# A graph layer with routed experts on one core: row scatters later, weights and rows loaded apart, and a reordered last part

### Which function is being tuned?

```python
def gnn(v, edge_weight, epsilon, w1, b1, g1, beta1, w2, b2, g2, beta2, src, dst):
    msgs = v[src] * edge_weight[:, None]
    agg = jax.ops.segment_sum(msgs, dst, num_segments=v.shape[0])   # 6250 x 256
    h = agg + epsilon * v
    h = relu(layer_norm(h @ w1.T + b1, g1, beta1))                  # 256 -> 512
    return relu(layer_norm(h @ w2.T + b2, g2, beta2))               # 512 -> 256

def ffn(x, Wr, br, ln_g, ln_b, W1, b1, W2, b2):                     # 8 experts, top 2
    probs = softmax(x @ Wr + br)
    top_p, top_idx = jax.lax.top_k(probs, 2)
    weights = top_p / top_p.sum(axis=-1, keepdims=True)
    xe = norm(x)[None] * ln_g[:, None, :] + ln_b[:, None, :]
    h = gelu(einsum('end,edh->enh', xe, W1) + b1[:, None, :])       # 256 -> 1024
    y = einsum('enh,ehd->end', h, W2) + b2[:, None, :]              # 1024 -> 256
    # out[token] = sum over its two experts of weight * y[expert, token]

x = x + gnn(layernorm(x), ...)
x = x + ffn(layernorm(x), ...)
```

### What does the change do?

Six things change together.

- The row scatters of a pair move from beat +42 to +48 of the pair, and the first expert tile of a pair from +54 to +62 (`FIRST_MOE`).
- SyncE's loads of one expert tile are split: the weights at the tile's beat -14 (they wait only for the list), the rows at -6 (they wait for the scatters). Before, both stood at -14, rows first.
- At the last pair, all beats within the pair are multiplied by 0.8, its scatters stand together at +31, and its first tile at +44.
- The eight writes of 128 filler rows behind each queue's end, at the last pair, go from SyncE's queue to ScalarE's; a ninth filler write, of a fixed place, goes to the second pair.
- The last checkpoint but one lists four more tiles (90 instead of 86 in all), full or not: a slot without a full tile points at filler rows. The last checkpoint lists 19 slots as before, so there are 109 slots instead of 105, of which 102 run in any case, as before; seven instead of three stand in conditional blocks.
- The filler's row number is written early, and the number of tiles in use is counted from the tiles left.

```diff
-FIRST_MOE = 54
+FIRST_MOE = 62
+LAST_MOE = 44
 MOE_EVERY = 16.5
 TAIL_EVERY = 6
+LAST_PACE = 0.8
+MAYBE = 4
...
         self.MOE = (ROUTED * nodes + experts * (P - 1)) // P
-        self.SURE = self.MOE - 3
         done = [p[-1] + 1 for p in self.pairs]
         self.upto = [max(0, (ROUTED * n * P - experts * (P - 1)) // P) for n in done]
-        self.upto[-1] = self.MOE
+        final = self.MOE - self.upto[-2]
+        self.upto[-2] += MAYBE
+        self.upto[-1] = self.upto[-2] + final
+        self.SLOTS = self.upto[-1]
+        self.SURE = self.SLOTS - 3 - MAYBE
...
-                at = self.beat[q] + FIRST_MOE
+                at = self.beat[q] + (LAST_MOE if q == self.NQ - 1 else FIRST_MOE)
...
@@ SyncE
+                pace = LAST_PACE if q == NQ - 1 else 1
...
-                if q == NQ - 1:
-                    yield at + 37
-                    sp.wait_ge(s_ends, 1)
-                    for e in range(E):
-                        n = sp.value_load(ends[0:1, e:e + 1], min_val=0, max_val=E * CAP)
-                        sp.dma_start(queue[bass.ds(n, P), :], pad[:, :]).then_inc(s_pad_rows, 16)
+                if q == 1:
+                    yield at + pace * 27
+                    sp.wait_ge(s_ring, 1)
                     sp.dma_start(queue[E * CAP:E * CAP + P, :], pad[:, :]).then_inc(s_pad_rows, 16)
 
-            def load_slots(j):
+            def load_rows(j):
                 q = plan.pair_of[j]
-                sp.wait_ge(s_list, q + 1)
...
-                if q == NQ - 1:
-                    sp.wait_ge(s_pad_rows, 16 * (E + 1))
+                if q >= NQ - 2:
+                    sp.wait_ge(s_pad_rows, 16 if q == NQ - 2 else 16 * (E + 1))
                 if j >= X_RING:
                     sp.wait_ge(s_added, 16 * (j - X_RING + 1))
                 at = sp.value_load(row_list[0:1, j:j + 1], min_val=0, max_val=E * CAP)
                 sp.dma_start(x_in[:, j % X_RING, :], queue[bass.ds(at, P), :]).then_inc(s_xin[j % X_RING], 16)
+
+            def load_weights(j):
+                sp.wait_ge(s_list, plan.pair_of[j] + 1)
                 e = sp.value_load(expert_list[0:1, j:j + 1], min_val=0, max_val=E - 1)
...
-                load_slots(j)
+                load_weights(j)
+                yield plan.moe_beat[j] - 6
+                load_rows(j)
                 yield plan.moe_beat[j] + 3
                 load_bias(j)
...
@@ ScalarE, in pair(q), behind the Exp; all beats of pair(q) are now at + pace * ...
+                if q == NQ - 1:
+                    yield at + pace * 37
+                    act.wait_ge(s_ends, 1)
+                    for e in range(E):
+                        n = act.value_load(ends[0:1, e:e + 1], min_val=0, max_val=E * CAP)
+                        act.dma_start(queue[bass.ds(n, P), :], pad[:, :]).then_inc(s_pad_rows, 16)
...
@@ GpSimd
-                        yield at + 42 + 2 * i + c
+                        if q < NQ - 1 or i + c == 0:
+                            yield at + (48 if q < NQ - 1 else 31) + 2 * i + c
...
@@ VectorE; first_terms, and the list at the last checkpoint
+                dve.wait_ge(s_zero, 1)
+                dve.tensor_copy(pad[:, D:D + 1].bitcast(I32), token_no[:, NT:NT + 1])
...
+                if last:
+                    dve.tensor_reduce(total[:, 0:1], left[:, :], AX_X, ALU.add)
...
                 if last:
-                    chain(dve.tensor_reduce(total[:, 0:1], full[:, :], AX_X, ALU.add))
-                    chain(dve.tensor_copy(tiles_used[:, :], total[:, 0:1]))
+                    chain(dve.tensor_scalar(tiles_used[:, :], total[:, 0:1], float(j0), None, ALU.add))
```

More of the change, by code:

```diff
@@ L103, in gnn_moe @@
     plan = Plan(NODES, edges, E)
-    NT, ET, W, NQ, MOE = plan.NT, plan.ET, plan.W, plan.NQ, plan.MOE
+    NT, ET, W, NQ, SLOTS = plan.NT, plan.ET, plan.W, plan.NQ, plan.SLOTS
     NG = NT // GROUP
@@ L140, in gnn_moe @@
         views = []
-        for width in (P, P, P, P, 1, 1, W, W, E, E, E * E, E, MOE - plan.upto[-2]):
+        for width in (P, P, P, P, 1, 1, W, W, E, E, E * E, E, SLOTS - plan.upto[-2]):
             views.append(const[:, at:at + width])
@@ L195, in gnn_moe @@
         row_f, exp_f = sb("row_f", [P, NEW]), sb("exp_f", [P, NEW])
-        row_list, expert_list = sb("row_list", [P, MOE], I32), sb("expert_list", [P, MOE], I32)
+        row_list, expert_list = sb("row_list", [P, SLOTS], I32), sb("expert_list", [P, SLOTS], I32)
         ends, tiles_used = sb("ends", [P, E], I32), sb("tiles_used", [P, 1], I32)
@@ L304, in pair @@
                 if t + AGG < NT:
-                    yield at + 3
+                    yield at + pace * 3
                     n = min(m, NT - (t + AGG))
@@ L309, in pair @@
                     sp.dma_start(tiled(agg[:, s * D:(s + n) * D]), tile_rows(base, t + AGG, n)).then_inc(s_base[s // 2], 16)
-                yield at + 25
+                yield at + pace * 25
                 sp.wait_ge(s_x1, q + 1)
                 sp.dma_start(tile_rows(out, t, m), x_tile[:, 0:m, :]).then_inc(s_x1_stored, 16)
-                if q == NQ - 1:
-                    yield at + 37
-                    sp.wait_ge(s_ends, 1)
-                    for e in range(E):
-                        n = sp.value_load(ends[0:1, e:e + 1], min_val=0, max_val=E * CAP)
-                        sp.dma_start(queue[bass.ds(n, P), :], pad[:, :]).then_inc(s_pad_rows, 16)
+                if q == 1:
+                    yield at + pace * 27
+                    sp.wait_ge(s_ring, 1)
                     sp.dma_start(queue[E * CAP:E * CAP + P, :], pad[:, :]).then_inc(s_pad_rows, 16)
-            def load_slots(j):
+            def load_rows(j):
                 q = plan.pair_of[j]
-                sp.wait_ge(s_list, q + 1)
                 for r in range(2):
@@ L356, in _ @@
             weave([pair(q) for q in range(NQ)] + [tile_loads(j) for j in range(plan.SURE)], lambda n: None, ET)
-            for j in range(plan.SURE, MOE):
+            for j in range(plan.SURE, SLOTS):
                 more = sp.alloc_register(f"more_sp{j}")
                 sp.reg_mov(more, j)
-                with sp.If_lt(more, sp.value_load(tiles_used[0:1, 0:1], min_val=0, max_val=MOE)):
-                    load_slots(j)
+                with sp.If_lt(more, sp.value_load(tiles_used[0:1, 0:1], min_val=0, max_val=SLOTS)):
+                    load_weights(j)
+                    load_rows(j)
                     load_bias(j)
@@ L390, in pair @@
                 at, m = plan.beat[q], len(plan.pairs[q])
-                yield at + 1
+                pace = LAST_PACE if q == NQ - 1 else 1
+                yield at + pace * 1
                 act.wait_ge(s_h0t, q + 1)
                 nc.scalar.copy(h0t[:, 0:m * D], node[0][:, 0:m * D]).then_inc(s_h0c, 1)
-                yield at + 8
+                yield at + pace * 8
                 deviation(q, 0, m)
                 for half in range(2):
-                    yield at + 12 + half
+                    yield at + pace * (12 + half)
                     act.wait_ge(s_z1t, 2 * q + half + 1)
@@ L403, in pair @@
                     ins.then_inc(s_a1, 1)
-                yield at + 20
+                yield at + pace * 20
                 deviation(q, 1, m)
-                yield at + 22
+                yield at + pace * 22
                 deviation(q, 2, m)
-                yield at + 25
+                yield at + pace * 25
                 deviation(q, 3, m)
-                yield at + 27
+                yield at + pace * 27
                 act.wait_ge(s_yt, q + 1)
@@ L414, in pair @@
                 nc.scalar.copy(rows[:, q % 2, 1, 0:m, 0:D], rows[:, q % 2, 0, 0:m, 0:D]).then_inc(s_rows2, 1)
-                yield at + 31
+                yield at + pace * 31
                 act.wait_ge(s_shift, q + 1)
                 nc.scalar.activation(scores[:, 0:m * E], work[:, 0:m * E], ACT.Exp).then_inc(s_exp, 1)
+                if q == NQ - 1:
[4 more added lines that the diff above has]
+                        act.dma_start(queue[bass.ds(n, P), :], pad[:, :]).then_inc(s_pad_rows, 16)
             def scale_rows(j):
@@ L451, in _ @@
             weave([pair(q) for q in range(NQ)] + [tile_work(j) for j in range(plan.SURE)], lambda n: None, ET)
-            for j in range(plan.SURE, MOE):
+            for j in range(plan.SURE, SLOTS):
                 more = act.alloc_register(f"more_act{j}")
                 act.reg_mov(more, j)
-                with act.If_lt(more, act.value_load(tiles_used[0:1, 0:1], min_val=0, max_val=MOE)):
+                with act.If_lt(more, act.value_load(tiles_used[0:1, 0:1], min_val=0, max_val=SLOTS)):
                     scale_rows(j)
@@ L514, in _ @@
             pool.wait_ge(s_list, NQ)
-            for j in range(plan.SURE, MOE):
+            for j in range(plan.SURE, SLOTS):
                 more = pool.alloc_register(f"more_pool{j}")
                 pool.reg_mov(more, j)
-                with pool.If_lt(more, pool.value_load(tiles_used[0:1, 0:1], min_val=0, max_val=MOE)):
```

(43 more changed lines are left out.)

### Where does the old version spend its time?

The page is one execution under the profiler, slowest core; times in us unless marked ns, Lnnn a source line. Parts: engine busy times, 40 slices in busy tenths (PEclk is TensorE's granted clock), DMA queues, the critical chain, the costliest instruction groups (busy, mean ns, idle before and its releaser), DMA issues.

```text
span 2630.8 us, 35973 instructions
## 1 busy us (share of the span) xinstructions
PE 2042.6 (78%) x9604; PEld 1611.8 (61%) x9604; DVE 1241.4 (47%) x4406; ACT 651.9 (25%) x1519; POOL 1810.4 (69%) x1817
## 2 busy tenths in 40 slices
PE   1678877787877877877787887877877787887698
PEld 0334444566666766756566666766756666666687
DVE  6345446445445445536445445445535445455300
ACT  4001111223213212312223223312312223223443
POOL 1777777777777777777777777777777777775111
PEclk9677678889888988989888888988988889898799
DMA  8934343564555555554554555555554554555364
GB/s 296 328 117 118 112 147 111 172 178 134 174 180 146 170 167 167 149 163 128 173 176 138 173 177 154 161 169 167 149 163 128 171 181 133 172 169 158 115 201 101
DMA packets 205012, 426.58 MB, mean 162 GB/s; under 512 B 37200, under 2 KB 122960, under 8 KB 204816
## 3 DMA queue, kind: packets, MB, share of 16 engines
q0 software_dynamic: 96768, 237.72, 32.5%
q1 hardware_dynamic: 108048, 186.54, 21.5%
HBM read 377.21 MB, written 46.90 MB: 161 GB/s over the span
## 4 chain that ended last, share of the span: by engine, by line
POOL 38%; PE 23%; issue 21%; DMA 11%; DVE 3%; ACT 2%; ACTq 1%; SPq 0%; POOLq 0%; DVEq 0%
POOL gathered L485 32%; DMA gathered<-normed_nodes,src_sb 10%; PE window L550 7%; PE up L630 6%; PE down_bank L641 6%; POOL out L506 4%; POOL expert_queues L496 3%; PE node L591 2%; PE node L573 1%; DVE n_stats L816 0%; DMA w_all<-x 0%; ACT w_all L377 0%; DVE select L770 0%; ACT xt L426 0%; PE node L583 0%
## 5 line engine op out<-in xcount | busy, mean ns | idle before, releaser
L485 POOL DMA_INDIRECT gathered<-normed_nodes,src_sb x1612 | 1548.8, 961 | 544.0 <-issue 509.3
L550 PE MATMUL window<-gathered,select 128*128 128x256 f32 x3224 | 1029.4, 437 | 420.1 <-DMA gathered<-normed_nodes,src_sb 400.2
L550 PEld LDWEIGHTS window<-gathered,select 128*128 128x128 f32 x3224 | 617.8, 213 | 707.8 <-issue 494.5
L770 DVE TENSOR_SCALAR select<-const,rel_sb,wgt_sb 128x128 f32<-128x128 f32 x1612 | 540.7, 364 | 967.2 <-PE window L550 934.5
L630 PEld LDWEIGHTS up<-xt,w_now 128*128 128x128 f32 x3264 | 453.7, 219 | 50.1 <-ACT xt L426 37.2
L630 PE MATMUL up<-xt,w_now 128*128 128x128 f32 x3264 | 462.1, 303 | 22.8 <-ACT xt L426 19.3
L641 PE MATMUL down_bank<-w_all,hid_t 128*128 x1632 | 416.9, 402 | 5.3 <-DVE y_sb L968 3.3
L641 PEld LDWEIGHTS down_bank<-w_all,hid_t 128*128 128x128 f32 x1632 | 323.9, 202 | 65.5 <-issue 19.6
L506 POOL DMA_INDIRECT out<-y_sb,x_in x102 | 164.8, 1616 | 191.7 <-DVE y_sb L970 148.2
L426 ACT ACTIVATE xt<-xt_bank,small 128x128 f32<-128x128 f32 x204 | 82.4, 454 | 844.7 <-issue 478.4
L437 ACT ACTIVATE hid_t<-up,small 128x128 f32<-128x128 f32 x816 | 232.8, 371 | 185.8 <-PE up L630 177.7
(11 more groups left out here) (138 smaller groups left out, 1183.5 us busy)
## 6 DMA issues: line engine op xcount, KB each, us to landing
w_now<-expert_w SPq DMA_DIRECT2D x102, 1024.0 KB, 7.2
gathered<-normed_nodes,src_sb POOLq DMA_INDIRECT x1612, 2.8
x_in<-expert_queues SPq DMA_DIRECT2D x102, 129.0 KB, 3.0
bias<-expert_b SPq DMA_DIRECT2D x102, 128.0 KB, 7.0
w_all<-expert_w SPq DMA_DIRECT2D x8, 1024.0 KB, 16.5
w_all<-x SPq DMA_DIRECT2D x7, 896.0 KB, 11.7
normed_nodes<-w_all SPq DMA_DIRECT2D x7, 896.0 KB, 5.5
own_terms<-w_all SPq DMA_DIRECT2D x7, 896.0 KB, 12.5
```

The source lines that it names most:

```text
L485: pool.indirect_dma_start(gathered[:, n % RING, :], None, x_scratch, bass.IndirectOffsetOnAxis(ap=src_sb[:, n:n + 1], axis=0)).then_inc(s_ ...
L550: nc.tensor.matmul(window[i % 2][:, 0:D], select[:, n % SELS, :], gathered[:, n % RING, :], start=(n % WINDOW == 0), stop=(n + 1 == edge_s ...
L770: dve.tensor_scalar(select[:, n % SELS, :], iota, rel_sb[:, n:n + 1], wgt_sb[:, n:n + 1], ALU.is_equal, ALU.mult).then_inc(s_select, 1)
```

### How long did it take before?

| | before |
|---|---|
| median of 3 runs | 2627.83 us (2621.9 to 2641.39) |
| profiled execution, its own time | 2632.66 us |
| span of the profile | 2630.8 us |
| TensorE matmul (PE) busy | 2042.6 us, 78% |
| VectorE (DVE) busy | 1241.4 us, 47% |
| ScalarE (ACT) busy | 651.9 us, 25% |
| GpSimd (POOL) busy | 1810.4 us, 69% |
| mean DMA rate | 162 GB/s |

### Faster or slower?

Run time went down by 0.8%.

The changed kernel takes 2607.99 us (median of 7 runs, 2604.34 to 2609.77) against 2627.83 us: 0.992 of the time before, 95% interval 0.9901 to 0.994. That is 20 us less, where 53 were forecast.

A forecast was written before the change was run, and what follows sets the result against it. GpSimd's queue was taken to set the pace while the edges last, TensorE the end. From 2,628 us, 43 us off the gathers, 11 us off the end and 1 us added gave 2575 us, range 2550 to 2604.

The forecast's parts named there:

- The gathers: GpSimd's queue up to the last gather: scatters six steps later remove most of 51.9 us slot-number waits, 43 us off.
- The end: Behind the last pair, TensorE's: four more tiles (30 us) cover a 21.17 us hole; net 11 us off.
- the way to the other side: Fewer than 90 full tiles: real ones pushed into conditional part, perhaps 15 us each; about 2,635 us; 0.03 slower by over 1%.
- Inside the last pair: Fewer expert matmuls stand between the last pair's steps, so PE may wait about 5 us inside it.
- ScalarE's queue: At the last pair, eight fill-up writes hold up ScalarE, and through its Gelu PE, for perhaps 5 us.
- The cover: Four more tiles (30 us) ahead of PE's 21.17 us hole behind the last pair cover it.
- The checks: Four more conditional checks cost under 2 us; 1 us in the sum.

### Why was the prediction wrong?

It forecast 2575 us, in three terms: 43 us off the gathers, 11 us off the end, and 1 us for more checks. Measured were 2607.99 us. In the profiles the saving is 23.1 us, 29.9 us short of the 53; 27.0 of these lie at the end and 2.9 in the gathers.

**The gathers: right in size.** The step said that GpSimd's queue sets the pace while the edges last, that 51.9 us of it were waits for slot numbers ahead of the row scatters, and that about 43 us would go. The last gather moved from 2404.8 to 2364.7 us, 40.1 us earlier. Of the 51.9 us, 47.2 stood ahead of the last gather, where none are left, and 5.8 us of short gaps before the scatters came back in their place (27.4 against 21.6). GpSimd's waits for room in the ring of gathered rows did not grow (34.4 against 34.7 us). The prediction put the end of the gathers at about 2403 us, where the last one starts at 2404.8; no term changes with it. The Trainium skill (DMA: Bandwidth & Descriptors, "SWDGE vs HWDGE vs iDMA") has it that a DMA issued from GpSimd has its descriptors computed by GpSimd's own cores. The trace agrees that such DMAs keep the engine: 961 ns for each of 1,612 gathers, 1,548.8 us of the span.

**The gathers: the cause was only half seen.** The prediction put the gain on the scatters' six steps alone. With the scatters put back to their old beat in the changed kernel, the last gather stays at 2364.2 us; with the scatters alone moved in the kernel before, it is at 2365.6 us; with only the first expert tile of each pair moved from beat +54 to +62, it is at 2364.3 us. Two parts of the change each remove the same wait, so they do not add. One makes GpSimd ask later. The other makes the numbers ready sooner: with the tiles shifted they are there one or two gathers before the scatters' old place, with the scatters alone moved one to four gathers behind it. PE and its weight load stood 189.6 us ahead of the turn of the normed rows in the kernel before, and 10.2 us with the tiles shifted. That these waits and the late numbers have one cause is argued and not shown, and which of the tile's pieces had delayed the chain was not separated. The split of weights and rows is not needed for the 40 us.

**The end: the step that failed.** The prediction let four more tiles cover the hole of 21 us behind the last pair, and allowed 5 us each for waits within the pair and for ScalarE: 11 us shorter, 10 with the checks. It is 17.0 us longer (226.0 to 243.0 us), and that is the main cause of the miss. 15.7 of these 27.0 us are a tile pushed out of the flow by an unfilled slot, which the sum put at nothing; the other 11.3 us are a gain that did not come. These are the stretches of the two traces, with PE's busy time and granted clock in each: of before, the rest of the edge work, the last pair, the hole behind it, the tiles in a row up to the 101st, and what follows it.

```profile
2404.80:2418.50 13.70, 8.07 (x47) 6.96 (x45) 9.52 (x53) 3.23 (x7) 6.45 (x6) 0.94 0.24 63
2418.50:2470.70 52.20, 46.83 (x265) 41.49 (x266) 18.13 (x64) 30.90 (x66) 4.92 (x3) 0.88 0.42 123
2470.70:2494.30 23.60, 6.62 (x24) 4.88 (x22) 8.63 (x42) 0.80 (x2) 7.18 (x6) 0.66 0.52 150
2494.30:2615.00 120.70, 118.11 (x782) 106.31 (x782) 10.92 (x29) 48.56 (x158) 21.65 (x14) 0.98 0.62 178
2615.00:2630.80 15.80, 3.72 (x16) 2.96 (x16) 1.52 (x4) 0.00 (x0) 3.08 (x2) 0.71 0.16 18
```

And of after, the same stretches, the last one in two (columns of both: window, us, busy time of PE, PEld, DVE, ACT, POOL, then the granted clock, the DMA share and GB/s):

```profile
2364.70:2377.20 12.50, 9.42 (x57) 8.35 (x56) 6.84 (x37) 3.56 (x9) 4.79 (x5) 0.99 0.25 74
2377.20:2422.80 45.60, 32.52 (x154) 26.51 (x154) 17.74 (x62) 17.96 (x39) 3.38 (x2) 0.78 0.39 119
2422.80:2438.00 15.20, 5.89 (x37) 5.08 (x37) 7.88 (x39) 4.48 (x11) 5.49 (x5) 0.84 0.73 201
2438.00:2575.40 137.40, 137.09 (x898) 123.15 (x898) 13.25 (x35) 55.10 (x178) 26.36 (x17) 0.98 0.61 173
2575.40:2589.40 14.00, 11.53 (x66) 9.77 (x66) 1.52 (x4) 3.08 (x10) 3.10 (x2) 1.00 0.17 19
2589.40:2607.70 18.30, 0.01 (x1) 0.00 (x0) 0.78 (x2) 0.00 (x0) 1.55 (x1) 0.62 0.08 11
```

- *A 103rd tile.* One of the four slots added at the last checkpoint but one had no full tile (89 are full there, counted with the reference), was filled with filler rows, and pushed one real tile past the 102 that run in the flow. It runs alone. With three more slots instead of four, 102 tiles run, the end is 227.3 us and the kernel takes 2592.87 us: this cost 15.7 us, nearly all of the 17.0, and 15.1 us by the medians. The prediction named the mechanism and priced it right, at 15 us a tile, but only as the way to the other side. Whether 90 full tiles exist depends on the data. No row of the profile before showed it; the reference, which could be run beforehand, does. It deserved a term of its own in the sum.
- *Inside the last pair.* Up to the end of the 101st tile the end takes 210.7 us against 210.2 (the stretches up to 2575.40 and up to 2615.00): no gain. PE's idle time there falls only from 30.6 to 25.8 us. Behind the pair it drops from 17.0 to 9.3 us, but within the pair it grows from 5.4 to 13.1 us; 5 us had been allowed for that, 7.7 came. Less other work stands between the pair's steps (154 matmuls of PE in the stretch instead of 265). That this is the reason is argued: no run changed the last pair's order alone.
- *ScalarE's queue.* The eight reads and writes keep its queue from 2425.4 to 2434.9 us, and PE waits 9.3 us for it right behind the pair. With the writes on SyncE's queue the end is 7.3 us shorter, 6.1 us by the medians; 5 us had been allowed. PE's first matmul behind that wait:

```profile
2438.00 2.29 PE L648 MATMUL up<-xt,w_now 128*128 128x128 f32 x9 [9.31 <-ACT xt L442]
```

- *More busy time.* PE is busy 184.9 us up to the end of the 101st tile, against 179.6 us. Most of the difference lies in the two dense layers of the last pair: eight matmuls of the first (line 591 after, 573 before) took 834 ns each against 650 ns, and sixteen of the second (line 609 after, 591 before) 607 ns against 379 ns, 4.3 us in all. The granted clock fits that: in the last pair its mean was 0.78 of 2.4 GHz, between the two levels of 1.2 and 2.4 GHz, where before it was 0.88, and PE was 71% busy there (32.52 of 45.6 us) instead of 90% (46.83 of 52.2 us).
- *The cover was not needed.* The prediction credited four more tiles (30 us) with covering the hole. With none more the kernel takes 2596.71 us and the end 229.2 us, within 1.9 us of that with three, and PE stands for 8.3 us behind the pair instead of 17.0. The tiles shifted by eight beats leave enough work there: in the kernel before with that shift alone, the end is 224.4 us, the shortest of all.

**The checks.** Four more conditional blocks were put at under 2 us, 1 us in the sum. Between the end of GpSimd's last output addition and the end of the kernel lie 8.5 us in the kernel before (2622.3 to 2630.8), 9.9 us in the changed kernel with none of the four slots (2583.2 to 2593.1) and 10.9 us with three of them (2579.5 to 2590.4). So three more blocks cost 1.1 us, as forecast; the other 1.3 us stand there without them, and their cause is open.

**The sum as it was:** 40.1 us off the gathers, 15.7 us back for the filler slot, 1.3 us back for all else at the end: 23.1 us, which is the difference of the two spans; by the medians it is 19.8 us. The measured outcome, 2607.99 us or 0.992 of before, is thus a gain that one constant gives by itself (first tile at +62: 2590.63 us, 0.9847), less what the reordered end costs.

### What carries over to other kernels?

A wait of the engine that sets the pace can be removed at either side, by asking later or by having the answer sooner; when a change does both, only one of them pays, and a run of each alone shows which to keep. Work that is promised ahead of the data ("up to four more tiles") has to be priced by what an unfilled slot pushes over the edge, here 15.7 us for one slot. And an end that is already limited by one engine's work gains nothing from being reordered unless that engine's idle and busy time fall over all of its stretches together, not only its idle time in the widest hole. How many tiles the data fills could also have been counted beforehand.

### What was unexpected in the hardware's numbers?

A read of an address and the issue of a DMA with it, eight times over, kept an engine's queue for about 1.2 us each time, and as long on ScalarE as on SyncE: from the start of the first write to the end of the eighth, with seven reads between, it was 8.82 us on ScalarE and 8.78 us on SyncE. These are the two rows, of the whole change and of the kernel with the writes on SyncE.

```profile
2426.07 8.82 ACTq L433 DMA_DIRECT2D expert_queues<-pad  x8
```

```profile
2423.83 8.78 SPq L329 DMA_DIRECT2D expert_queues<-pad  x8
```
